# Score matmuls of the sorted heads as 64x32 tiles of TensorE, with one softmax unit per head

**Trace summary.** How to read it: one execution, slowest core, us unless ns; L and a number is a source line. 1 busy time by engine, 2 the same in 40 slices (tenths; PEclk the granted TensorE clock), 3 DMA queues, 4 the chain that set the end, 5 groups by cost and what they waited for, 6 DMA issues and landing times.

```text
span 490.7 us, 10963 instructions; the slowest of 8 cores (487.8 to 490.7 us)
## 1 busy us (share of the span) xinstructions
PE 471.5 (96%) x3583; PEld 401.4 (82%) x3583; DVE 331.6 (68%) x602; ACT 280.3 (57%) x506; POOL 112.8 (23%) x103
## 2 busy tenths in 40 slices
PE   7699999999999999999999999999999999999995
PEld 7478888897989989898887888888788888888874
DVE  4448768898879868697672423777667766776674
ACT  2436536747578574775776355555555555455533
POOL 5017603303140040400151123222322222222200
PEclk9879999999999999999999999999999999999999
DMA  8932400100100010011030111111112111210002
GB/s 209 321 92 74 111 12 1 47 2 2 44 21 27 1 45 2 1 47 44 1 87 8 37 44 43 48 61 44 43 43 66 44 43 45 64 44 23 0 3 86
DMA packets 12726, 24.28 MB, mean 49 GB/s; under 512 B 1152, under 2 KB 5376, under 8 KB 12544
## 3 DMA queue, kind: packets, MB, share of 16 engines
q1 hardware_dynamic: 12096, 22.42, 15.2%
q10 hardware_dynamic: 576, 1.17, 0.9%
HBM read 20.44 MB, written 1.05 MB: 44 GB/s over the span
## 4 chain that ended last, share of the span: by engine, by line
PE 84%; DVE 7%; issue 3%; ACT 3%; DMA 1%; DVEq 0%; POOL 0%; ACTq 0%; POOLq 0%
PE ps L587 23%; PE ps L589 22%; PE ps L588 22%; PE ps L671 5%; PE ps L749 3%; PE ps L701 2%; PE ps L726 2%; PE ps L734 2%; DMA xb<-in_x 1%; DVE pr L1120 1%; ACT qz L932 1%; DVE rmax L1118 1%; DVE stats L1030 1%; PE ps L716 1%; PE ps L773 1%
## 5 line engine op out<-in xcount | busy, mean ns | idle before, releaser
L990 ACT ACTIVATE slots_l<-ps,consts 128x512 f32<-128x512 f32 x80 | 55.0, 688 | 94.0 <-PE ps L589 93.1
L572 POOL TENSOR_TENSOR mixed_l<-rows_x,mixed_h 128x512 fp32r<-128x512 f32 x40 | 51.8, 1296 | 171.7 <-ACT mixed_h L981 171.7
L1243 DVE TENSOR_TENSOR slots_l<-slots_l 128x512 f32<-128x512 f32 x64 | 44.3, 692 | 55.1 <-ACT slots_l L990 55.1
L1249 DVE TENSOR_TENSOR wl<-slots_l,wh 128x512 fp32r<-128x512 f32 x80 | 54.9, 686 | 30.5 <-ACT wh L1001 30.5
L587 PE MATMUL ps<-wh,mixed_h 128*128 128x512 f32 x160 | 63.1, 394 | 2.0 <-DVE wl L1249 1.9
L587 PE MATMUL ps<-xh,mixed_h 128*128 128x512 f32 x160 | 62.7, 392 | 0.0
L588 PE MATMUL ps<-wl,mixed_h 128*128 128x512 f32 x160 | 62.5, 391 | 0.0
L589 PE MATMUL ps<-wh,mixed_l 128*128 128x512 f32 x160 | 62.5, 391 | 0.0
L589 PE MATMUL ps<-xh,mixed_l 128*128 128x512 f32 x160 | 62.4, 390 | 0.0
L588 PE MATMUL ps<-xl,mixed_h 128*128 128x512 f32 x160 | 62.3, 389 | 0.0
L893 ACT ACTIVATE kv<-ps 64x256 f32<-64x256 f32 (+1 forms) x72 | 39.8, 622 | 28.0 <-PE ps L589 27.7
(11 more groups left out here) (147 smaller groups left out, 948.4 us busy)
## 6 DMA issues: line engine op xcount, KB each, us to landing
rows_x<-in_block_w SPq DMA_DIRECT2D x40, 256.0 KB, 2.6
wst<-in_pair_w SPq DMA_DIRECT2D x8, 512.0 KB, 4.1
rows_x<-slots_l SPq DMA_DIRECT2D x32, 64.0 KB
featw<-in_feat_w SPq DMA_DIRECT2D x1, 1536.0 KB, 17.9
slots_l<-in_x SPq DMA_DIRECT2D x2, 512.0 KB, 13.0
acc<-in_own SPq DMA_DIRECT2D x1, 1024.0 KB, 20.3
out<-acc SPq DMA_DIRECT2D x4, 256.0 KB, 2.3
consts<-in_consts ACTq DMA_DIRECT2D x1, 566.0 KB, 13.0
```

The costliest lines, as they stand in the source:

```text
L572: nc.gpsimd.tensor_tensor(ffn_l[:, k % SLOTS, :], stage[:, k % SLOTS, :], ffn_h[:, k % SLOTS, :].bitcast(F32), ALU.subtract).then_inc(bloc ...
L990: nc.scalar.activation(hid[:, n % 2, :], psum("h", k, t), ACT.Silu, bias=bias[:, k:k + 1]).then_inc(*free_of(("h", k, t)))
L1243: nc.vector.tensor_tensor(src, src, cwb[:, r % 2, t * FT:(t + 1) * FT], ALU.mult).then_inc(hid_scaled, 1)
L1249: nc.vector.tensor_tensor(gw[:, n % 2, :], hid[:, n % 2, :], gh[:, n % 2, :].bitcast(F32), ALU.subtract).then_inc(g_ready, 1)
```

**Starting point.**

| | before |
|---|---|
| time, median of 3 runs | 492.87 us (492.43 to 492.9) |
| the profiled execution: its own time | 492.2 us |
| the profiled execution: span of the slowest core (all cores) | 490.7 us (487.8 to 490.7) |
| TensorE (PE) busy | 471.5 us, 96% of the span |
| VectorE (DVE), ScalarE (ACT), GpSimd (POOL) busy | 331.6, 280.3, 112.8 us |
| mean granted TensorE clock of the slowest core | 0.988 |
| the chain that ended last | PE 84%, DVE 7%, issue 3%, ACT 3% |

**Task.**

```python
bk_r = jnp.einsum('buv,bvtd->butd', R, bk)
bv_r = jnp.einsum('buv,bvtd->butd', R, bv)
bk2 = jnp.concatenate([bk_r, bk], axis=2)
bv2 = jnp.concatenate([bv_r, bv], axis=2)
dots2 = jnp.einsum('buie,buje->buij', bq, bk2) * dh ** (-0.5)
attn2 = jax.nn.softmax(dots2, axis=-1)
sink_out = jnp.einsum('buij,buje->buie', attn2, bv2)
```

**Change tried.** For sorted pairs the queries are evicted without zeros, in one activation per half of the tokens, into the first half of the memory of `qz`. A score matmul takes one head and one bucket: 64 rows (a row tile by head) and 32 weight columns (a column tile by the bucket's place in a group of four), 64 keys wide. Unit `s` is now one head with all 32 buckets; both units are made in the step of unit 0, and the step of unit 1 is empty on TensorE. The eviction of `pt` places its columns accordingly, and each `pv` step waits for the evictions of both `pt` steps. The schedule of steps is as it was.

```diff
+        q_plain = qz[:].rearrange("p u h q -> p (u h q)")[:, 0:OWN]
...
-                else:
-                    wait_evicted(pe, "q", p, n)
-                    wait_kv(p, n)
-                    for j in (4 * g + i for g in range(4) for i in (0, 2, 1, 3)):
-                        u = 16 * n + j
-                        jj = j // 2 % 2
-                        at = (j // 4 * 2 + j % 2) * 2 * W
-                        last = pe.matmul(outp[jj * DH:(jj + 1) * DH, at:at + 2 * W], qz[:, u].rearrange("p h q -> p (h q)"),
-                                         kv[0][:, u * 2 * W:(u + 1) * 2 * W], start=True, stop=True)
...
+            def sorted_scores(p, n):
+                if n == 1:
+                    return
+                for s in range(2):
+                    wait_free("s", p, s)
+                    wait_evicted(pe, "q", p, s)
+                wait_kv(p, n)
+                for j in range(BANK // (2 * W)):
+                    for b in range(P // W):
+                        u = 2 * (4 * (j // 2) + b) + j % 2
+                        last = [pe.matmul(psum("s", p, s)[b * W:(b + 1) * W, j * 2 * W:(j + 1) * 2 * W], q_plain[half(s), u * W:(u + 1) * W],
+                                          kv[0][half(s), u * 2 * W:(u + 1) * 2 * W], start=True, stop=True) for s in range(2)]
+                for s in range(2):
+                    full(last[s], "s", p, s)
...
-                wait_evicted(pe, "pt", p, k if p < LOCAL_PAIRS else k // 2)
+                for n in [k] if p < LOCAL_PAIRS else range(2):
+                    wait_evicted(pe, "pt", p, n)
...
+                if p in SINKS:
+                    nc.scalar.activation(q_plain[:, i * FT:(i + 1) * FT], psum("q", p, i), ACT.Copy).then_inc(*free_of(("q", p, i)))
+                    return
...
-                        last = nc.scalar.activation(ptz[rows, 8 * n:8 * n + 8, r, :],
-                                                    psum("pt", p, n)[rows].rearrange("p (w m) -> p w m", m=2 * W), ACT.Copy)
+                        last = nc.scalar.activation(ptz[rows, :, r, n * W:(n + 1) * W],
+                                                    psum("pt", p, n)[rows].rearrange("p (w q) -> p w q", q=W), ACT.Copy)
```

More of the change, by code:

```diff
@@ L704, in scores @@
             def scores(p, n):
+                if p in SINKS:
+                    sorted_scores(p, n)
+                    return
                 outp = psum("s", p, n)
                 wait_free("s", p, n)
-                if p < LOCAL_PAIRS:
-                    wait_evicted(pe, "q", p, n * FTILES // 4)
-                    wait_kv(p, n)
[L710 to L718, removed]
-                else:
-                    wait_evicted(pe, "q", p, n)
-                    wait_kv(p, n)
-                    for j in (4 * g + i for g in range(4) for i in (0, 2, 1, 3)):
-                        u = 16 * n + j
-                        jj = j // 2 % 2
-                        at = (j // 4 * 2 + j % 2) * 2 * W
-                        last = pe.matmul(outp[jj * DH:(jj + 1) * DH, at:at + 2 * W], qz[:, u].rearrange("p h q -> p (h q)"),
-                                         kv[0][:, u * 2 * W:(u + 1) * 2 * W], start=True, stop=True)
@@ L728, in scores @@
-                full(last, "s", p, n)
+                wait_evicted(pe, "q", p, n * FTILES // 4)
+                wait_kv(p, n)
+                pe.wait_ge(masks_ready, 1)
+                at = {0: 0, 3: 2}.get(n, 1)
+                pe.matmul(outp, identr[:], lmask[:, at:at + 4, :].rearrange("p w k -> p (w k)"), start=True, stop=False)
+                for j in range(4):
+                    w = 4 * n + j
+                    last = pe.matmul(outp[:, j * P:(j + 1) * P], qz[:, 2 * w:2 * w + 2].rearrange("p u h q -> p (u h q)"),
+                                     kv[0][:, window(w)],
+                                     start=False, stop=j == 3)
@@ new lines, in scores @@
+                full(last, "s", p, n)
+            def sorted_scores(p, n):
[4 more added lines that the diff above has]
+                    wait_evicted(pe, "q", p, s)
+                wait_kv(p, n)
+                for j in range(BANK // (2 * W)):
[5 more added lines that the diff above has]
+                    full(last[s], "s", p, s)
```

**Forecast.** The prediction took TensorE, busy for 96% of the span, as the bound: 492.9 + 8 (product waits) + 0.5 (query wait) - 2 (scores) = 499.4, rounded to 499 us, with 493.5 to 502 in 8 of 10 cases.

**Outcome.** The kernel now needs 1.8% more time.

| | before | after |
|---|---|---|
| time, median of 4 runs each, on the same chip | 492.65 us (491.98 to 492.9) | 501.23 us (500.39 to 502.05) |
| ratio to before, 95% interval | | 1.018 (1.016 to 1.0201) |
| the profiled execution: its own time | 492.2 us | 502.05 us |
| the profiled execution: span of the slowest core (all cores) | 490.7 us (487.8 to 490.7) | 500.5 us (495.1 to 500.5) |
| TensorE busy | 471.5 us, 96% | 468.1 us, 94% |

The change costs 8.6 us. The head of the page after says where to look: TensorE is busy for 3.4 us less than before, in a span that is 9.8 us longer, so the time went into gaps between its instructions. The last line shown is the chain that ended last.

A forecast was written before the change was run, and what follows sets the result against it.

The forecast's parts named there:

- this step, its place and its five occurrences: First product step, right behind the second transposes, now needs the second half's eviction; five pairs lose near 8 us.
- one stretch, that of pair 5: Second transposes end at 179.45; products, which started at 179.80, would start near 181.4, 1.6 us later.
- about 1.5 us for each of the five: Loss per pair at the product steps, near 8 us together; the last pair's products stand behind expert work.
- the shorter query eviction: ScalarE's query eviction halves from 1.20 us, so ScalarE runs some 0.5 us earlier at the second eviction.
- The saving in the scores: Score matmuls of the six sorted pairs, 2.16 us a pair before, were to save 2 us in all.
- a pace of 15 ns from one record to the next: Score matmuls at the sort logits' pace: 128 records take 1.9 us, six pairs save about 1 us.
- eight tiles fully side by side: Score matmuls fully parallel save 6 us; with stalls of 1 us each, 492 us; faster by over 0.2%: 0.10.
- a tile is a quarter of the array: Score matmuls: a sorted pair has 64 afterwards, each said to take a quarter of the array.
- The wait for the queries: Scores now wait for the second half's query eviction too, which takes back perhaps 0.5 us.
- The main term: The new wait of the product steps for the second eviction: five pairs, about 1.5 us each, near 8 us.
- nothing behind the stalls on TensorE would give them back: Near 8 us lost at the product steps reaches the end, as nothing behind them on TensorE recovers it.

**Why the kernel got slower, and where the prediction was right and wrong.**

**The main cause: products that now wait for ScalarE.** A softmax unit became one head, so every product step needs the transposed probabilities of both units, and the first one stands right behind the second unit's transposes. TensorE waits there five times, 9.6 us in sum, where the kernel before waited 0.7 us. With this wait alone added to the kernel before, it took 509.1 us instead of 492.8; with the whole change kept and the first products placed later in the order it took 492.6 us, and the same order without the change 493.4 us. The prediction named this step, its place and its five occurrences, forecast 499 us with 493.5 to 502 as range, and 501.2 us was measured.

**The size of one stall.** The prediction worked out one stretch, that of pair 5 (counted from 0), in which the products of pair 4 were to start 1.6 us later, and took about 1.5 us for each of the five, 8 us in sum. For pair 5, and for pair 7 alike, that was right: the wait grew from 0.35 to 1.87 us, by 1.52 us. The second eviction ended 1.7 us behind the second transposes, where before it ended 2.4 us behind them; 0.5 us had been allowed for the shorter query eviction, and 0.6 came. What was too small is the other stretches. In those of pairs 3, 4 and 6 the products had not waited at all before, so their whole stall of 1.9 to 2.0 us is new. These are the products of pair 4's stretch, first before and then after:

```profile
146.26 1.15 PE L749 MATMUL ps<-ptz,v 128*64 128x64 f32 x32
149.10 1.19 PE L760 MATMUL ps<-ptz,v 128*64 128x64 f32 x32 [1.97 <-ACT ptz L970]
```

In sum the stalls are 8.9 us more than before.

**The saving in the scores.** The prediction took 2 us for the six pairs, a value between two rates: a pace of 15 ns from one record to the next, as in the kernel's sort logits (tiles of 128 rows by 32 weight columns, so column tiles alone), and eight tiles fully side by side. Its words that a tile is a quarter of the array are wrong, 64 of 128 rows by 32 of 128 columns are an eighth, but no term used them. Measured: 1.41 instead of 2.16 us a pair, 4.5 us in all. The 128 records of a pair (two for each matmul) start over 1.47 - 0.22 = 1.25 us, 9.8 ns from one to the next, where the sort logits have 15 and the old scores 30. So with two row tiles beside the column tiles the pace is 1.5 times that of column tiles alone, and not twice. The Trainium skill, "TensorE: Matmul & The Clock Gate", section "Part 3: Packing small matmuls — row/col tiling", says that a weight load overlaps running matmuls only where the row group differs. The paces would fit that, as the score loop alternates the two row groups and the sort logits do not; but in the records of the sort logits 47 of 48 weight loads also start while one of their matmuls runs, so the trace does not show that this is the reason.

**The wait for the queries.** Both units are scored in one step, which needs both halves' queries, and the last projection stands one short step ahead. The forecast allowed 0.5 us; it is 1.7 us, six waits of 0.22 to 0.52 us, although the eviction itself fell from two activations of 0.59 us to one of 0.60 us.

**What the prediction did not have.** First, gaps of TensorE that end at nothing the profile shows, in or right behind the new score steps: 0.8 to 1.3 us once on every core, and 2.3 to 2.5 us once more on three of the eight. Neither the kernel before nor the kernel with the wait alone shows them at these places, so they come with the small matmuls and not with the stalls. What causes them was not tried; the last section has what the trace says of it. Second, the clock: behind one of the stalls on seven of the eight cores, and behind each of the three longer gaps, the granted clock falls to 1.2 GHz for some microseconds. In the changed kernel one core went from pair 3's first score to pair 4's in 36.6 us with such a dip (130.76 to 167.39), another in 35.2 us without one (133.80 to 168.99), so a dip costs about 1.4 us.

On the slowest core the sum is then: waits for the probabilities +8.9, for the queries +1.7, the two gaps +3.6, the scores -4.5, together +9.7 us. Two dips, behind the first stall and behind the longer gap, add about 2.8 us, and two waits that got shorter (for an expert's split weights from 0.8 to 0.4 us, for the probabilities from GpSimd from 0.4 us to none) take off 0.8: 11.7 us, against 11.45 us from the first sorted score to the last group of matmuls on TensorE (379.22 us on the same core before, 390.67 after). On core 0, without the longer gap and with one dip, the first four terms give +7.1 us and the dip 1.4, 8.5 us against 8.1 us measured.

That the total of the prediction came out within 2.2 us is in part luck: the saving that it had too small (by 2.5 us) and the gaps and dips that it did not have run against each other. The main term was near by itself, 8 us against 8.9. That nothing behind the stalls on TensorE would give them back held nearly: the two waits that got shorter are 0.8 us, and the order that removes the stalls returned the whole 8.6 us.

**What to carry to other kernels.**

When a change regroups a unit of work, follow each consumer's wait to its place in the order: if the consumer stands right behind the last producer, the eviction's latency on the other engine is paid once for each round, here on an engine that is busy for 96% of the span. The remedy is to move independent work in between; here groups of matmuls did it, and in the kernel before the same order cost nothing clear of the noise (493.4 against 492.8 us). Price a stall on TensorE by its length and by the clock that may fall behind it: with the wait alone the stalls grew by 11.4 us and the kernel by 16.3 us.

**What was not expected of the hardware.**

Records of tiles of 64 rows by 32 columns started every 9.8 ns, 64 matmuls (128 records) in 1.41 us, where 32 matmuls of 128 rows by 64 columns took 2.16 us. In the changed kernel TensorE stood still for 2.44 us in the midst of one score step, with 114 of 128 records done, and came back with a lower clock. Timeline of TensorE on the slowest core, and the granted clock in the stretches of the gap and behind it (busy columns are PE, PEld, DVE, ACT and POOL; then the clock):

```profile
256.10 1.35 PE L735 MATMUL ps<-kv,qz 64*32 64x64 f32 x114 [0.22 <-ACT qz L942]
259.90 0.34 PE L735 MATMUL ps<-kv,qz 64*32 64x64 f32 x14 [2.44 <-issue]
```

```profile
255.00:257.40 2.40, 2.18 (x121) 1.89 (x120) 1.38 (x2) 1.64 (x3) 1.60 (x2) 1.00 0.55 173
257.40:259.90 2.50, 0.06 (x5) 0.00 (x0) 0.00 (x0) 0.00 (x0) 1.60 (x2) 1.00 0.33 102
259.90:263.00 3.10, 3.10 (x31) 3.00 (x31) 2.15 (x4) 1.73 (x3) 0.00 (x0) 0.68 0.33 92
263.00:266.00 3.00, 3.00 (x12) 2.41 (x11) 2.09 (x4) 2.41 (x4) 0.47 (x1) 0.76 0.00 0
```

The step has 128 records of matmuls and 128 of weight loads in about 1.4 us. That the supply of instructions falls behind at this density would fit three things in the traces. The gaps stand at the same instruction wherever they occur: the short ones behind record 10 of the matmuls (L702) that follow the first sorted pair's score step, the long ones behind record 114 of the sixth pair's score step. All eleven of this kernel, on its eight cores, end 1.2 to 1.6 us behind the end of a 16 KB packet of the DMA queue that the profile marks as carrying instructions. And in the sixth pair's step, on the three cores with the gap such a packet started 0.9 to 1.4 us into the step, while on the five without it one had ended 0.6 to 0.9 us ahead of the step; with the products later in the order, all eight cores have the gap (1.9 to 2.5 us) and all eight have the packet 0.6 to 1.5 us into the step. In other score steps, though, a packet comes as late and TensorE does not stop, and no run changed the supply, so the cause is not shown.
